# Edge units of a graph layer: add to the stored node rows instead of rewriting them whole

## The edit

The scatters get `compute_op=ALU.add`: each adds its rows to what `out` holds. The edge units no longer copy the destination's row (`XD`) nor multiply by `wo`; the matmul that turns the sums back to rows takes the identity alone, without the row of ones and the bias row, and VectorE copies its result out of PSUM instead of adding `XD`. The weights `wo` and `wag` are neither zeroed nor loaded. The scatters still wait until all node rows are stored.

```diff
                                 in_=Os[:, t.slot(), g, :], in_offset=None, bounds_check=last_row,
-                                oob_is_err=False).then_inc(scattered[t.slot()], 16)
+                                oob_is_err=False, compute_op=ALU.add).then_inc(scattered[t.slot()], 16)
...
-                await_free(eng, proj_ready if b is n_ else out_ready, t, 4)
+                await_free(eng, proj_ready if b is n_ else edge_ready, t, 4)
...
-                                 (wv[0:D, :], W[:, 3 * D:4 * D]), (wo[D:P, :], W[:, 0:D]),
-                                 (we[0:D, :], a["L1_gnn_We_kernel"]), (wag[0:D, :], a["ident"][0:D, 0:D]),
-                                 (wag[D:D + 1, :], wb[:, 0:D])):
+                                 (wv[0:D, :], W[:, 3 * D:4 * D]),
+                                 (we[0:D, :], a["L1_gnn_We_kernel"])):
...
-                    if t.has(4, EU):
-                        await_unit(eng, e_.xf_ready, t, 4)
-                        await_free(eng, oe_ready, t, 4)
-                        eng.activation(XD[:, t.slot(4)],
-                                       e_.xf[:, t.slot(4)].rearrange("p (g e) d -> p g e d", e=2)[:, :, 1],
-                                       ACT.Copy).then_inc(xd_ready, 1)
...
-                        await_unit(eng, xd_ready, t, 7)
                         await_slot_free(eng, o_stored, t, 7)
-                        eng.tensor_tensor(Oe[:, t.slot(7)], XD[:, t.slot(7)],
-                                          pO[t.slot(7, 2)][:, 0:GROUPS * D].rearrange("p (g d) -> p g d", g=GROUPS),
-                                          ALU.add).then_inc(oe_ready, 1)
+                        eng.tensor_copy(Oe[:, t.slot(7)],
+                                        pO[t.slot(7, 2)][:, 0:GROUPS * D].rearrange("p (g d) -> p g d", g=GROUPS)
+                                        ).then_inc(oe_ready, 1)
...
                         for g in range(GROUPS):
-                            eng.matmul(o[:, g * D:g * D + D], e_.HT[:, t.slot(6), g * P:g * P + P], wo[:, :],
-                                       start=True, stop=False)
-                            mm = eng.matmul(o[:, g * D:g * D + D], AG[:, t.slot(6), g * P:g * P + P], wag[:, :],
-                                            start=False, stop=True)
+                            mm = eng.matmul(o[:, g * D:g * D + D], AG[:, t.slot(6), g * P:g * P + P],
+                                               ident[0:D, 0:D], start=True, stop=True)
```

More of the change, by code:

```diff
@@ L1024, in build @@
             wv = sb(c, "wv", [P, D])
-            wo = sb(c, "wo", [P, D])
             we = sb(c, "we", [P, D])
-            wag = sb(c, "wag", [P, D])
             bq = sb(c, "bq", [D, 4])
@@ L1031, in build @@
             Gr = sb(c, "Gr", [P, RING, 2 * GROUPS, D])
-            XD = sb(c, "XD", [P, RING, GROUPS, D])
             sm = sb(c, "sm", [D, RING, UNIT])
@@ L1038, in build @@
             MS = sb(c, "MS", [D, 2, UNIT])
-            AG = sb(c, "AG", [P, RING, UNIT])
+            AG = sb(c, "AG", [D, RING, UNIT])
             Oe = sb(c, "Oe", [P, RING, GROUPS, D])
@@ L1060, in build @@
             side_loaded = sems(c, "side_loaded")
-            xd_ready = sem(c, "xd_ready")
             edge_ready = sem(c, "edge_ready")
@@ L1074, in build @@
             DEPTH = 7
-            ZEROED = 9
+            ZEROED = 5
             links4 = [0]
@@ L1096, in plus_shift @@
                 await_unit(eng, b.v2_ready, t, 2)
-                await_free(eng, on_ready if b is n_ else xd_ready, t, 2)
+                await_free(eng, on_ready if b is n_ else e_.xc_ready, t, 2)
                 eng.tensor_tensor(b.xf[:, t.slot(2)], b.v2[:, :, :],
@@ L1228, in _ @@
                 wc = a["L1_gnn_W_bias"].rearrange("(k d o) -> k d o", k=4, o=1)
-                eng.wait_ge(w_zeroed, 6)
+                eng.wait_ge(w_zeroed, 4)
                 for dst, src in ((whh[0:D, 0], W[:, 0:D]), (whh[D:P, 1], W[:, 0:D]),
                                  (wkq[0:D, :], W[:, 2 * D:3 * D]), (wkq[D:P, :], W[:, D:2 * D]),
-                                 (wv[0:D, :], W[:, 3 * D:4 * D]), (wo[D:P, :], W[:, 0:D]),
-                                 (we[0:D, :], a["L1_gnn_We_kernel"]), (wag[0:D, :], a["ident"][0:D, 0:D]),
-                                 (wag[D:D + 1, :], wb[:, 0:D])):
+                                 (wv[0:D, :], W[:, 3 * D:4 * D]),
+                                 (we[0:D, :], a["L1_gnn_We_kernel"])):
                     eng.dma_start(dst, src).then_inc(w_loaded, 16)
@@ L1315, in _ @@
             def _(eng):
-                for t_ in (whh, bh, wv, wo, we, wag):
+                for t_ in (whh, bh, wv, we):
                     eng.memset(t_[:], 0.0).then_inc(w_zeroed, 1)
@@ L1326, in _ @@
                 eng.sem_inc(var_ready, 1)
-                for t_ in (ea, AG):
-                    eng.memset(t_[:], 0.0).then_inc(w_zeroed, 1)
+                eng.memset(ea[:], 0.0).then_inc(w_zeroed, 1)
                 eng.wait_ge(fold_rstd_ready, 2)
@@ L1334, in _ @@
                 link(eng.tensor_copy(sh2b[:, :], pO[0][:, D:2 * D]))
-                eng.wait_ge(w_zeroed, ZEROED - 1)
-                eng.memset(AG[D:D + 1, :, :], 1.0).then_inc(w_zeroed, 1)
-                eng.wait_ge(w_loaded, 16 * (9 + ROWS + 4))
+                eng.wait_ge(w_loaded, 16 * (6 + ROWS + 4))
                 eng.tensor_tensor(bt[:, 0:1], bq[:, 0:1], bq[:, 1:2], ALU.add).then_inc(bt_ready, 1)
@@ L1393, in edges @@
                         await_free(eng, out_ready, t, 6)
-                        eng.tensor_tensor_scan(AG[0:D, s], sm[:, s], MS[:, s2],
-                                               0.0 if t.first(6) else AG[0:D, (s - 1) % RING, UNIT - 1:UNIT],
+                        eng.tensor_tensor_scan(AG[:, s], sm[:, s], MS[:, s2],
+                                               0.0 if t.first(6) else AG[:, (s - 1) % RING, UNIT - 1:UNIT],
                                                ALU.mult, ALU.add).then_inc(ag_ready, 1)
```

## The program it belongs to

```python
def _L1_gnn_ref(node_features, edge_features, W_kernel, W_bias, We_kernel, We_bias, senders, receivers):
    proj = node_features @ W_kernel + W_bias
    h, Q, K, V = jnp.split(proj, 4, axis=-1)
    key_edges = K[senders]
    value_edges = V[senders]
    query_edges = Q[receivers]
    edges = query_edges + key_edges + (edge_features @ We_kernel + We_bias)
    eta = jax.nn.sigmoid(edges)
    nodes = h + jax.ops.segment_sum(eta * value_edges, receivers, num_segments=num_nodes)
    return nodes
...
x = x + _L0_gnn_ref(h, edge_index, ...)
h = jnp.maximum(_layernorm(x, axis=-1), 0.0)
x = x + _L1_gnn_ref(h, edge_attr_64, ..., src, dst)
```

## Where the time went without the edit

| what | value |
|---|---|
| time, median of 3 | 4294.9 us (4291.95 to 4296.85) |
| profiled execution | 4296.18 us, its span 4294.4 us |
| last stage, first gather starts | 2516.6 us |
| last stage, last gather starts | 3774.4 us |
| first scatter starts, last one starts | 3782.6 us, 4285.2 us |
| a scatter: min, median, max on GpSimd | 966, 972, 1623 ns |
| a gather: min, median, max on GpSimd | 1006, 1145, 2013 ns |
| one scatter from issue to landing | 2.1 us |
| GpSimd idle before the 392 scatters | 116.6 us, with nothing to wait for in the profile ("issue"); 10.9 us for the load of `sidx` |
| DMA engines, 3900 to 4200 us | queue of the scatters 6.4% of 16 engines, queue of the loads 10.5% |

### Its profile

How to read it: one execution, slowest core, us unless ns; L and a number is a source line. 1 busy time by engine, 2 the same in 40 slices (tenths; PEclk the granted TensorE clock), 3 DMA queues, 4 the chain that set the end, 5 groups by cost and what they waited for, 6 DMA issues and landing times. The chain is left out here.

```text
span 4294.4 us, 53020 instructions
## 1 busy us (share of the span) xinstructions
PE 2715.9 (63%) x12178; PEld 1320.7 (31%) x12178; DVE 2827.2 (66%) x4498; ACT 1653.0 (38%) x3337; POOL 2861.7 (67%) x2356
## 2 busy tenths in 40 slices
PE   5779999999999700057777746676688886640000
PEld 0014444444444300023333324444344442320000
DVE  8989999999999700024444469999899985530000
ACT  5655555555555300023443423333455543320000
POOL 6778888888877877710000048888888887777777
PEclk9999999999999855589999978878888887775555
DMA  7852222222222111112222236666555554431111
GB/s 235 248 174 70 73 73 73 70 73 71 71 72 71 53 46 47 46 60 80 79 80 82 79 112 200 201 200 200 179 172 171 175 160 122 124 90 47 47 47 39
DMA packets 392753, 462.76 MB, mean 108 GB/s; under 512 B 139784, under 2 KB 202504, under 8 KB 392678
## 3 DMA queue, kind: packets, MB, share of 16 engines
q10 hardware_dynamic: 172674, 258.12, 18.5%
q1 hardware_dynamic: 144740, 131.99, 10.0%
q0 software_dynamic: 75264, 71.75, 8.1%
HBM read 286.40 MB, written 180.63 MB: 109 GB/s over the span
## 5 line engine op out<-in xcount | busy, mean ns | idle before, releaser
L1200 POOL DMA_INDIRECT Gr<-y_rows,gidx x784 | 1020.4, 1302 | 915.5 <-DMA gidx<-in_gather_rows 681.2
L405 POOL DMA_INDIRECT Gr<-in_x,gidx x784 | 1029.0, 1313 | 254.0 <-issue 228.8
L415 POOL DMA_INDIRECT z_rows<-Os,oidx x392 | 428.9, 1094 | 127.3 <-issue 116.1
L1210 POOL DMA_INDIRECT out_rows<-Os,sidx x392 | 383.1, 977 | 127.5 <-issue 116.6
L903 DVE TENSOR_SCALAR R<-ps,b1c 128x512 f32<-128x512 f32 x196 | 147.0, 750 | 382.7 <-PE ps L971 379.2
L866 ACT ACTIVATE R<-ps,b1c 128x512 f32<-128x512 f32 x196 | 134.7, 687 | 383.5 <-PE ps L971 372.8
L461 PE MATMUL ps<-B,sel 128*128 128x512 f32 x392 | 195.0, 620 | 105.8 <-DVE B L737 105.7
L649 DVE TENSOR_TENSOR_SCAN GM<-KEEP,GM,PR 128x512 f32<-128x512 f32 x194 | 245.7, 1266 | 0.0
L759 DVE TENSOR_REDUCE st<-ps 1x64 f32<-1x512 f32 (+1 forms) x2 | 0.8, 414 | 366.0 <-PEq L154 366.0
L933 PE MATMUL ps<-ones,fold 1*128 1x1 f32 x4 | 1.0, 352 | 371.5 <-DVEq L894 371.5
L1436 PE MATMUL ps<-ea,we 128*64 128x512 f32 x196 | 149.2, 855 | 125.3 <-ACT HT_edges L1161 123.5
(11 more groups left out here) (187 smaller groups left out, 6840.9 us busy)
## 6 DMA issues: line engine op xcount, KB each, us to landing
X_nodes<-in_x ACTq DMA_DIRECT2D x196, 256.0 KB, 3.1
X_edges<-x_ends ACTq DMA_DIRECT2D x196, 256.0 KB, 2.7
z_rows<-hn ACTq DMA_DIRECT2D x98, 256.0 KB, 2.1
x_ends<-Gr SPq DMA_DIRECT2D x98, 256.0 KB, 2.1
Os<-o_rows SPq DMA_DIRECT2D x196, 128.0 KB
Zt<-z_rows SPq DMA_DIRECT2D x98, 256.0 KB, 2.8
y_rows<-Y SPq DMA_DIRECT2D x98, 256.0 KB, 2.0
y_ends<-Gr SPq DMA_DIRECT2D x98, 256.0 KB, 3.6
```

Source lines behind the costliest of these rows:

```text
L405: eng.indirect_dma_start(out=Gr[:, t.slot(), 2 * g + side, :], out_offset=None, in_=a["x"], in_offset=bass.IndirectOffsetOnAxis(ap=gidx[:, ...
L415: eng.indirect_dma_start(out=z_rows, out_offset=bass.IndirectOffsetOnAxis(ap=oidx[:, t.slot(), g:g + 1], axis=0), in_=Os[:, t.slot(), g, : ...
L1200: eng.indirect_dma_start(out=Gr[:, t.slot(), 2 * g + side, :], out_offset=None, in_=y_rows, in_offset=bass.IndirectOffsetOnAxis(ap=gidx[:, ...
L1210: eng.indirect_dma_start(out=out, out_offset=bass.IndirectOffsetOnAxis(ap=sidx[:, t.slot(), g:g + 1], axis=0), in_=Os[:, t.slot(), g, :], ...
```

## A guess before measuring

The prediction took GpSimd's in-order issue of gathers and scatters to bound the last stage. Adding costs 78 us, less 3 us from the gathers: 4294.9 + 75 = 4370 us, with a range of 4284 to 4490 us.

## On the chip

Change in run time: +4.6%.

| | before | after |
|---|---|---|
| time, median | 4294.8 us (4291.95 to 4296.85, 4 runs) | 4494.1 us (4493.06 to 4495.62, 4 runs) |
| span of the profiled execution | 4294.4 us | 4491.2 us |
| first and last gather of the last stage start | 2516.6, 3774.4 us | 2513.6, 3750.0 us |
| first and last scatter start | 3782.6, 4285.2 us | 3758.9, 4482.4 us |
| a scatter on GpSimd, median | 972 ns | 1542 ns |

The kernel is slower: the ratio of after to before is 1.0465, with a 95% interval of 1.0447 to 1.0483. That is 199 us by the medians and 196.8 us between the two spans.

A forecast was written before the change was run, and what follows sets the result against it.

The forecast's parts named there:

- what bounds the stage: Last stage: GpSimd issues 784 gathers, then 392 scatters, in order, each 0.3 us after the one before, without waiting for data.
- the DMA engines have room: Last stage at 4000 us: DMA engines 17% busy, so transfers would have to become about six times as expensive to bind.
- the price of adding on GpSimd: Each of 392 last-stage scatters: adding costs GpSimd 0.2 us more, 78 us in all; from 0 to 0.49 us, or 192 us.
- the gain on the gathers: Last-stage gathers: less VectorE work disturbs GpSimd, at about 0.2 us per us; at most 8 us gained, 3 us taken.
- The other side: Last stage: adding scatters issue as fast as plain ones, gathers gain 8 us: 4285 us; faster by over 0.2%: chance 0.12.

## Afterwards

### Why the prediction was right in its direction and wrong in its size

**The cause.** GpSimd takes 1542 ns to issue a scatter that adds and 972 ns for one that overwrites, at 392 scatters in a row and with nothing else on the path there. From 4000 to 4100 us all other compute engines are idle and GpSimd issues 55 scatters where it issued 79. With the adding taken from the scatters alone, and all else of the change kept, they took 972 ns and the kernel 4273.4 us in place of 4494.1. That shows the cause: 220.7 us for the adding, less 21.4 us by which the rest of the change falls under the 4294.8 us of before.

**Right: what bounds the stage.** I said that GpSimd's order of 784 gathers and then 392 scatters sets the end, each issue 0.3 us behind the one before. It does after the change too. Half of the small matmul passes and a ScalarE copy of 400 ns per unit went away, and no time with them: with these gone, but the start of the stage as before, the gathers ran 1255.6 us from the first to the last, against 1257.8 before the change.

**Right, but by a wrong measure: the DMA engines have room.** I said that transfers would have to become about six times as expensive to bind, from all engines being 17% busy. The scatters' own transfers did become 6.4 times as expensive: their queue took 6.4% of the engines' time for 158 scatters in 200 us before, and 28.4% for 109 after. They still did not bind, since 10.4 of the 17% were the loads beside them; at the pace of before it would have taken about 14 times (90 / 6.4). With every row number out of range, so that 0.12 MB moved in 200 us where 2.82 MB had, a scatter kept its 1543 ns. A scatter lands 3.1 us after its issue, not 2.1, and 2.7 us with every row out of range. So about 0.6 of that 1.0 us comes without any row, as GpSimd's longer issue does, and 0.4 us goes with the rows. Of an accumulating DMA the Trainium skill says, on the page "DMA: Bandwidth & Descriptors", section "Rules for kernel authors", that it reads its destination and writes it later; the 0.4 us agrees with that.

**The step that failed: the price of adding on GpSimd.** I took 0.2 us a scatter, 78 us in all, and as the most 0.49 us, half of a plain scatter's 977 ns, on the ground that its time is that of a read and a write for each of 128 rows and that adding makes it a third. It measured 0.57 us, over that bound: 222.7 us of busy time. Even with the gathers' gain of 24 us taken off, that put the time at 4494 us, past the 4370 I forecast and past the top of the range, 4490. The division was wrong, because most of the time is not the rows'. With all scatters of one kind in each kernel (medians):

| | 128 rows | 32 rows | per row | at 0 rows, by the line |
|---|---|---|---|---|
| overwriting | 972 ns | 866 ns | 1.1 ns | 831 ns |
| adding | 1542 ns | 1309 ns | 2.4 ns | 1231 ns |
| extra | 570 ns | 443 ns | 1.3 ns | 400 ns |

The last two columns are worked out: per row, (1542 - 1309) / 96 and (972 - 866) / 96; the last is the straight line drawn on to no rows, where nothing was measured. By it about 400 of the 570 ns belong to the instruction and 170 to its 128 rows. Between the two, 64 rows in a kernel that mixed the kinds cost 486 ns extra, and the line gives 400 + 64 x 1.3 = 483. What GpSimd does in the 400 ns no run shows. The packets do not explain them: an adding scatter makes about its rows plus 16 packets (144 at 128 rows, 48 at 32) and a plain one 32 at either size, so from 32 to 128 rows an adding scatter's packets triple while its time grows by 18%. That plain scatters depend little on their rows agrees with what the Trainium skill states on "DMA: Bandwidth & Descriptors", section "Anatomy of one DMA — SWDGE (gpsimd) path", that many descriptors can be emitted before their added cost shows.

**The second step that failed: the gain on the gathers.** I reckoned that gathers are slowed by VectorE's work at about 0.2 us for each us, so that at most 8 us would come back, and took 3. The two windows that I took this from give 0.3 (a gather 0.22 us longer beside 0.73 us more of VectorE's work), so at most 12 us; that too is half of what came. The last gather started 24.4 us sooner, of which 3.0 us were an earlier first gather; kernels that are the same up to the scatters have their first gather anywhere between 2513.6 and 2518.0 us, so these may be chance. It was not the work that I reckoned with: VectorE's copy takes 418 ns where the addition took 421, and with the start of the stage put back as before and the light edge units kept, the gathers took 1336 ns from 2700 to 3000 us, beside VectorE's work on the node tiles (the node stretch), and 1404 ns from 3200 to 3500 us, beside its work on the edge units (the edge stretch), against 1337 and 1400 before the change, and the kernel 4513.5 us. What acted was the dropped zeroing and loading at the start: with the old places of the tiles kept, but nothing zeroed or loaded for them, the gathers ran 1237.3 us from the first to the last, and with the zeroing and loading as well 1255.6 us. A gather takes 1.01 or 1.50 us in the node stretch by where it falls in VectorE's round, and the change let VectorE's round begin 16.1 us after the first gather and not 19.0. A start made some 2 us later, with nothing else changed ahead of the scatters (18.1 us behind the first gather), brought the mean from 1283 back to 1337 ns; the old addresses with the early start left it at 1283. For the edge stretch I can't say how the start acts: there the later start alone left 1352 ns. That the gain was 24 us and not 3 was luck of the start, not the lighter work.

**The other side.** The way in which the kernel would have been faster, an adding scatter issued as fast as a plain one, is what the run without the adding shows in effect: 4273.4 us. I had put it at 4285; the other 12 us are in the main the gathers' gain that I had not seen.

### What to carry to other kernels

Where GpSimd's issue of indirect DMAs ends last, look at what each of them costs GpSimd, however idle the DMA engines are and however few rows are in range; here adding cost 0.57 us each, 392 times. Work that is saved on engines that have time doesn't pay for that: with the lighter edge units, but the start of the stage as before, the last gather started 3.1 us sooner (3771.3 against 3774.4 us). When a price is not in the profile, ask first which part of the nearest row's time goes by its size: a range built by dividing a mostly fixed time by its parts was too narrow here.

### What the runs showed of the hardware that was not expected

- An adding indirect scatter of 128 rows of 256 bytes takes GpSimd 1542 ns, a plain one 972 ns. Of the 570 ns, 486 are still there at 64 rows and 443 at 32; a straight line puts about 400 at none.
- Rows whose number lies out of range cost GpSimd as much as the others: 1543 ns with all of them out, 1542 ns with most in.
- Adding makes a scatter's transfers 6.4 times as expensive for the DMA engines (28.4% of 200 us for 109 scatters, against 6.4% for 158), though the rows are as many.
- A stream of gathers and VectorE's round fall into a fixed step: before the change, gathers in the node stretch go 1.50, 1.50, 1.01 us again and again, and a start some 2 us later moved the changed kernel's mean from 1283 to 1337 ns. In before, in after and with the later start, all gathers that start 1.3 to 1.9 us into VectorE's round, where its two reductions run, take 1.01 or 1.02 us; after has short ones at other places too. With the whole start put back that was worth 19 us of a 4.5 ms kernel (4513.5 against 4494.1 us), so a small gain or loss beside GpSimd's gathers can be luck. That VectorE can hold up GpSimd, and only it among the compute engines, is the rule in the Trainium skill on "SBUF — State Buffer", section "Who interferes with whom". The trace of after agrees so far that with VectorE busy 55% (27.46 of the 50 us from 3700 us on), 11 of the last 12 gathers take 1.01 us; no run here tests which of VectorE's instructions holds one up.
